# Weight splits moved to VectorE beside the shared units, attention moved beside routed units 16 to 47

## The edit

`A0`, the unit beside which attention starts, goes from 5 to 16, so attention runs beside routed units 16 to 47. POOL splits pieces 0 to 27 before the loop and none in it. Pieces 28 to 71 are split by DVE at the end of iterations 0 to 15, by the counts in `SPLITS`; SyncE loads them and stores them, and between these transfers it stores the decays and products and spreads the products (iterations 4 to 11) and clears the whole output (iteration 12). POOL adds each finished sequence into the cleared output, every fourth unit from 21 to 49, where before two were stored plainly and six added at every second unit from 38.

```diff
--- before.py
+++ after.py
@@ -33,15 +33,15 @@
 NU = NS + NR
 
 
-
-A0 = 5
-EARLY = (NS - A0) // NC
-
-ADD_AT = A0 + NT + 1
+A0 = NS
+PIECES = 8
+
+
+SPLIT = 28
+SPLITS = (3, 1, 3, 2, 1, 4) + (3,) * (NS - 6)
 
 MU = 4
 MC = -(-NR // MU)
-PIECES = 8
 PW = 512
 LN_EPS = 1e-5
 NORM_EPS = 1e-12
@@ -209,6 +209,7 @@
         gathered = sems("gathered0", "gathered1")
 
         raw_in, w_stored = sems("raw_in0", "raw_in1"), sems("w_stored0", "w_stored1")
+        later_in, later_stored = sems("later_in0", "later_in1"), sems("later_stored0", "later_stored1")
         w_cast, w_split, b1_in, b2_in = sems("w_cast", "w_split", "b1_in", "b2_in")
         w_in = [sem(f"w_in{q}") for q in range(PIECES)]
 
@@ -224,7 +225,7 @@
         kp_ready, qs_ready, vp_ready, y_ps, kvst_ps, stmp_done, S_half, S_ready = sems(
             "kp_ready", "qs_ready", "vp_ready", "y_ps", "kvst_ps", "stmp_done", "S_half", "S_ready")
         yT_ready, out_ps, res_done = sems("yT_ready", "out_ps", "res_done")
-        summed, out_stored = sems("summed", "out_stored")
+        summed = sem("summed")
 
         def states_before(t):
             return (NC - 1) * (t // NC) + min(t % NC, NC - 1)
@@ -235,6 +236,17 @@
         def wait(eng, signal, count):
             if count > 0:
                 eng.wait_ge(signal, count)
+
+        def piece_of(n):
+            e, q = divmod(n, PIECES)
+            if q < PIECES // 2:
+                return w_all[e, :, 0:KD * FF].rearrange("p (k f) -> p k f", k=KD)[:, :, q * U:(q + 1) * U]
+            return w_all[e, :, q * PW:(q + 1) * PW]
+
+        def raw_part(n):
+            if n % PIECES < PIECES // 2:
+                return raw[n % 2][:, :].rearrange("p (k f) -> p k f", k=KD)
+            return raw[n % 2][:, :]
 
         def tile_of(i):
             t = i - A0
@@ -278,22 +290,47 @@
                     store_xn(j + 2)
                 store_rec(j)
 
-            sp.wait_ge(rT_cleared, 1)
-            sp.dma_start(decay_d.rearrange("(g r) t -> r g t", g=NG), rTs.rearrange("p (g t) -> p g t", g=NG))\
-                .then_inc(rows_stored, 16)
-            sp.wait_ge(PT_ready, NG)
-            sp.dma_start(prod_d.rearrange("(g r) t -> r g t", g=NG), PTs.rearrange("p (g t) -> p g t", g=NG))\
-                .then_inc(rows_stored, 16)
-            sp.wait_ge(rows_stored, 32)
+            def load_piece(n):
+                if n < PIECES * (NE + 1):
+                    wait(sp, w_split, n - 1)
+                    sp.dma_start(raw_part(n), piece_of(n)).then_inc(later_in[n % 2], 16)
+
             of_head = prod_d.rearrange("(n k) t -> k n t", k=H)
             to_head = rec_d.rearrange("n (h r) w -> h n r w", r=DK)
-            for a in range(KD):
-                for h in range(HH):
-                    sp.dma_start(to_head[h][:, :, R_P + a * P:R_P + (a + 1) * P],
-                                 of_head[a * HH + h].unsqueeze(1).broadcast_to([NT, DK, P])).then_inc(prod_spread, 16)
-            sp.wait_ge(h_ps, 4 * (A0 + 2))
-            sp.dma_start(out_tiles[:, NC * EARLY:NT, :], zeros[:, 0, :].unsqueeze(1).broadcast_to(
-                [P, NT - NC * EARLY, D])).then_inc(out_cleared, 16)
+            heads = [(a, h) for a in range(KD) for h in range(HH)]
+            load_piece(SPLIT)
+            load_piece(SPLIT + 1)
+            n = SPLIT
+            for i, pieces in enumerate(SPLITS):
+                if i == 1:
+                    sp.wait_ge(rT_cleared, 1)
+                    sp.dma_start(decay_d.rearrange("(g r) t -> r g t", g=NG), rTs.rearrange("p (g t) -> p g t", g=NG))\
+                        .then_inc(rows_stored, 16)
+                    sp.wait_ge(PT_ready, NG)
+                    sp.dma_start(prod_d.rearrange("(g r) t -> r g t", g=NG), PTs.rearrange("p (g t) -> p g t", g=NG))\
+                        .then_inc(rows_stored, 16)
+                for _ in range(pieces):
+                    sp.wait_ge(w_split, n + 1)
+                    sp.dma_start(wsp[(n - PIECES) // PIECES, n % PIECES], hl[n % 2][:, :].bitcast(F32)).then_inc(
+                        later_stored[n % 2], 16)
+                    load_piece(n + 2)
+                    n += 1
+                if i == 4:
+                    sp.wait_ge(rows_stored, 32)
+                if 4 <= i < 12:
+                    for a, h in heads[2 * (i - 4):2 * (i - 3)]:
+                        sp.dma_start(to_head[h][:, :, R_P + a * P:R_P + (a + 1) * P],
+                                     of_head[a * HH + h].unsqueeze(1).broadcast_to([NT, DK, P])).then_inc(
+                            prod_spread, 16)
+                if i == 12:
+                    sp.dma_start(out_tiles[:, :, :], zeros[:, 0, :].unsqueeze(1).broadcast_to([P, NT, D])).then_inc(
+                        out_cleared, 16)
+
+            def piece_ready(n):
+                if n + PIECES < SPLIT:
+                    sp.wait_ge(w_stored[n % 2], 16 * (n // 2 + 1))
+                else:
+                    sp.wait_ge(later_stored[n % 2], 16 * ((n + PIECES - SPLIT) // 2 + 1))
 
 
 
@@ -305,14 +342,14 @@
                     first = sp.value_load(run_first[0:1, e - 2:e - 1], min_val=4 * NS + 1, max_val=4 * NU - 7)
                 for q in range(PIECES // 2):
                     n = (e - 1) * PIECES + q
-                    sp.wait_ge(w_stored[n % 2], 16 * (n // 2 + 1))
+                    piece_ready(n)
                     sp.wait_ge(h_ps, first + q)
                     sp.dma_start(wf[:, q, :].bitcast(F32), wsp[e - 1, q]).then_inc(w_in[q], 16)
                 sp.wait_ge(gelu_done, KF * done)
                 sp.dma_start(b1f[:, :], b1[e]).then_inc(b1_in, 16)
                 for q in range(PIECES // 2, PIECES):
                     n = (e - 1) * PIECES + q
-                    sp.wait_ge(w_stored[n % 2], 16 * (n // 2 + 1))
+                    piece_ready(n)
                     sp.wait_ge(o_ps, first + q - PIECES // 2)
                     sp.dma_start(wf[:, q, :].bitcast(F32), wsp[e - 1, q]).then_inc(w_in[q], 16)
                 if e == 1:
@@ -322,21 +359,14 @@
                 sp.dma_start(b2f[:, :], b2[e:e + 1, :].broadcast_to([P, D])).then_inc(b2_in, 16)
 
             sp.wait_ge(added, 32 * NR)
-            sp.wait_ge(summed, 16 * (B - EARLY))
+            sp.wait_ge(summed, 16 * B)
 
         @block.gpsimd
         def _(pool):
             def load_raw(n):
-                if n >= PIECES * (NE + 1):
-                    return
-                e, q = divmod(n, PIECES)
-                wait(pool, w_split, n - 1)
-                if q < PIECES // 2:
-                    of, to = w_all[e, :, 0:KD * FF].rearrange("p (k f) -> p k f", k=KD)[:, :, q * U:(q + 1) * U], raw[
-                        n % 2][:, :].rearrange("p (k f) -> p k f", k=KD)
-                else:
-                    of, to = w_all[e, :, q * PW:(q + 1) * PW], raw[n % 2][:, :]
-                pool.dma_start(to, of).then_inc(raw_in[n % 2], 16)
+                if n < SPLIT:
+                    wait(pool, w_split, n - 1)
+                    pool.dma_start(raw_part(n), piece_of(n)).then_inc(raw_in[n % 2], 16)
 
             def split(n):
                 load_raw(n + 1)
@@ -391,21 +421,15 @@
 
             def add_sequence(b):
                 pool.wait_ge(res_done, NC * (b + 1))
-                if b < EARLY:
-                    pool.dma_start(out_tiles[:, NC * b:NC * (b + 1), :], res[:, NC * b:NC * (b + 1), :]).then_inc(
-                        out_stored, 16)
-                    return
                 pool.wait_ge(out_cleared, 16)
-                wait(pool, added, 32 * (ADD_AT + 2 * (b - EARLY) - 1 - NS))
+                wait(pool, added, 32 * (A0 + NC * (b + 1) - NS))
                 pool.dma_start(out_tiles[:, NC * b:NC * (b + 1), :], res[:, NC * b:NC * (b + 1), :],
                                accum_op=ALU.add).then_inc(summed, 16)
 
             def add_rows(k):
                 pool.wait_ge(y_ready, 2 * (k + 1))
                 wait(pool, added, 32 * k)
-                wait(pool, summed, 16 * min(max(0, (NS + 1 + k - ADD_AT) // 2 + 1), B - EARLY))
-                if k == 0:
-                    pool.wait_ge(out_stored, 16 * EARLY)
+                wait(pool, summed, 16 * max(0, min(B, (NS + k - A0) // NC)))
                 for h in range(2):
                     pool.indirect_dma_start(out[:, :], id_of(k, h), yb[k % 2][:, h, :], None, bounds_check=TOK - 1, oob_is_err=False,
                                             compute_op=ALU.add)\
@@ -413,11 +437,11 @@
 
             pool.iota(row_no[:, :], [[P, NT + 2]], base=0, channel_multiplier=1).then_inc(numbered, 1)
             load_raw(0)
-            for n in range(3 * PIECES):
+            for n in range(SPLIT):
                 split(n)
             pool.wait_ge(pad_stored, 32)
             pool.wait_ge(kp_cleared, 2)
-            tile, piece = 0, 3 * PIECES
+            tile = 0
             for i in range(NU + 1):
                 if NS <= i + 2 < NU:
                     gather(i + 2)
@@ -435,18 +459,11 @@
```

(26 more changed lines are left out.)

## What the kernel has to compute

```python
x = L0_attn_x                       # (8, 512, 256)
xn = _layernorm(x, axis=-1)
x = x + _L0_attn_ref(xn, ...) + _L0_ffn_ref(xn, ...)

# attention, per head of 16 features
k = k / jnp.maximum(norm(k), EPS); k_bar = k.mean(axis=-1)
rho = (1.0 - sigmoid(W_lambda * k_bar + b_lambda)) * sigmoid(W_gamma * k_bar + b_gamma)
S = r * S + (1.0 - r) * einsum('bhv,bhk->bhvk', v_t, k_t)
y_t = einsum('bhv,bhvk->bhk', q_t, S)            # then out @ Wo.T

# feed-forward: 256 -> 1024 -> 256
h = gelu(x @ w1.T + b1);  out = h @ w2.T + b2
shared_out + sum over 8 experts of we * _ffn(xf, w1, b1, w2, b2)   # we from the top 2 of 8
```

## The kernel as it stood

| | before |
|---|---|
| median of 3 runs | 1018.4 us (1017.88 to 1019.73) |
| profiled execution | 1008.63 us |
| its span | 1006.7 us |
| PE / DVE / POOL / ACT busy | 891.1 / 664.0 / 627.2 / 444.3 us |
| granted TensorE clock, mean | 0.951 |

### One profiled run, no edit

How to read it: one execution, slowest core, us unless ns; L and a number is a source line. 1 busy time by engine, 2 the same in 40 slices (tenths; PEclk the granted TensorE clock), 3 DMA queues, 4 the chain that set the end, 5 groups by cost and what they waited for, 6 DMA issues and landing times. The chain is left out here.

```text
span 1006.7 us, 20795 instructions
## 1 busy us (share of the span) xinstructions
PE 891.1 (89%) x8228; PEld 851.1 (85%) x8228; DVE 664.0 (66%) x922; ACT 444.3 (44%) x878; POOL 627.2 (62%) x603
## 2 busy tenths in 40 slices
PE   2888769909799988899989899999999999999995
PEld 2778769809688888899889889999999999999995
DVE  6555368828569778889988888888786333433331
ACT  4657555323234243353434434445443445444441
POOL 4366577328687788778888887446464445645433
PEclk9999979959798998999999999999999999999998
DMA  9999976855945658977898868556666473555320
GB/s 316 188 343 358 373 257 215 235 186 152 272 113 139 213 115 196 340 267 249 277 314 278 287 216 262 198 172 190 244 194 183 84 203 63 79 150 133 59 31 1
DMA packets 98511, 204.94 MB, mean 204 GB/s; under 512 B 23840, under 2 KB 62256, under 8 KB 94320
## 3 DMA queue, kind: packets, MB, share of 16 engines
q0 software_dynamic: 35776, 75.42, 28.9%
q1 hardware_dynamic: 47920, 68.67, 22.5%
q10 hardware_dynamic: 14720, 59.52, 16.2%
HBM read 132.37 MB, written 77.22 MB: 208 GB/s over the span
## 5 line engine op out<-in xcount | busy, mean ns | idle before, releaser
L626 PE MATMUL ps_low<-xT_hi,wf 128*128 128x256 f32 x880 | 254.6, 289 | 10.5 <-DMA b1f<-b 6.3
L730 PE MATMUL ps_o<-wf,g_hi 128*128 128x256 f32 x880 | 256.8, 292 | 0.8 <-DVE yb L1044 0.8
L565 ACT ACTIVATE g_sb<-ps_low,b1f 128x256 f32<-128x256 f32 x440 | 181.5, 473 | 170.5 <-PE ps_low L628 169.8
L731 PE MATMUL ps_o<-wf,g_hi 128*128 128x256 f32 x880 | 251.2, 286 | 0.0
L732 PE MATMUL ps_o<-wf,g_lo 128*128 128x256 f32 x880 | 250.7, 285 | 0.0
L627 PE MATMUL ps_low<-xT_lo,wf 128*128 128x256 f32 x880 | 249.9, 284 | 0.0
L410 POOL DMA_INDIRECT out<-yb,meta_all x78 | 138.2, 1772 | 179.3 <-DVE yb L1047 113.2
L628 PE MATMUL ps_low<-xT_hi,wf 128*128 128x256 f32 x880 | 249.8, 284 | 0.0
L626 PEld LDWEIGHTS ps_low<-xT_hi,wf 128*128 128x128 f32 x880 | 170.2, 193 | 14.5 <-DMA b1f<-b 7.6
L730 PEld LDWEIGHTS ps_o<-wf,g_hi 128*128 128x128 f32 x880 | 169.9, 193 | 5.7 <-DVE yb L1044 1.0
L627 PEld LDWEIGHTS ps_low<-xT_lo,wf 128*128 128x128 f32 x880 | 170.3, 193 | 0.0
(11 more groups left out here) (171 smaller groups left out, 1406.8 us busy)
## 6 DMA issues: line engine op xcount, KB each, us to landing
wsp<-hl POOLq DMA_DIRECT2D x64, 512.0 KB, 5.7
mem<-decay_d ACTq DMA_DIRECT2D x32, 1024.0 KB, 6.3
wf<-wsp SPq DMA_DIRECT2D x64, 512.0 KB, 6.3
rec<-rec_d ACTq DMA_DIRECT2D x32, 640.0 KB, 8.6
raw<-w_all POOLq DMA_DIRECT2D x72, 256.0 KB, 6.5
rec_d<-mem SPq DMA_DIRECT2D x8, 2048.0 KB, 8.7
res<-x SPq DMA_DIRECT2D x8, 512.0 KB, 10.2
xs<-g_sb SPq DMA_DIRECT2D x8, 512.0 KB, 7.8
```

Of the source, the lines that this page charges most:

```text
L565: act.activation(g_sb[:, j, :], low[:, j // 2, (j % 2) * U:(j % 2 + 1) * U], ACT.Gelu_apprx_tanh, bias=b1f[:, j:j + 1]).then_inc(gelu_done, 1)
L626: pe.matmul(dst, lh, rh, start=(k == 0), stop=False)
L730: pe.matmul(dst, g_hi[p][:, j, own], wh, start=(j == 0 and m == 0), stop=False)
L731: pe.matmul(dst, g_hi[p][:, j, own], wl, start=False, stop=False)
```

## A guess before measuring

TensorE was taken to bound the loop of 55 units, unevenly. Terms -27 - 55 + 15 + 10 + 15 = -42 us took 1018.4 to about 976; it took 974 us, between 948 and 1002.

## On the chip

Slower: a run takes 0.57% more time than it did.

| | before | after |
|---|---|---|
| median of 4 runs | 1018.14 us (1016.72 to 1019.73) | 1024.04 us (1021.77 to 1026.11) |
| ratio, with its 95% interval | | 1.0057 [1.0031, 1.0083] |
| span of the profiled execution | 1006.7 us | 1019.8 us |
| PE / DVE / POOL / ACT busy | 891.1 / 664.0 / 627.2 / 444.3 us | 886.9 / 662.6 / 477.8 / 445.4 us |
| granted TensorE clock, mean | 0.951 | 0.947 |

The changed kernel is slower by 0.57%. The medians differ by 5.9 us, the two profiled spans by 13.1 us, because the profiled execution of the kernel before (1008.63 us) was 9.5 us faster than its median; what follows takes the spans apart.

A forecast was written before the change was run, and what follows sets the result against it.

The forecast's parts named there:

- the price of a split burst: Plain units from 5 on, 11 units: a burst of some 9 us makes a unit about 13.3 instead of 11.9 us, +15.
- their early finish: Spreads of the products: moving attention to units 16 to 47 lets them finish early, so the 202 to 229 us hole goes, -27.
- Attention without splits on POOL: Units with attention: the 20.2 slow units of 18.3 us each become 15.6 us ones, -55 us.
- The hole before the first tile: 202 to 229 us: TensorE waits 26.5 us for ScalarE, itself behind the wait for spread products; claimed to go, -27.
- The first routed unit: Unit 16: SyncE can fetch the first expert only after the last store, a new wait of about 15 us.
- The first five units: Units before 5, already 14.4 us each, also hold routing arithmetic beside DVE's new pieces: +10 us.
- The feared way to end slower: All 32 attention units stay slow from routed adds, 86 us instead of 55, time about 1030 us; slower by over 0.2%: 0.05.

## Looking back

### Why the prediction was wrong

The forecast was about 974 us, faster by 4%; the kernel took 1024.04 us, slower by 0.57% than 1018.14 us.

**The main cause.** VectorE's new splits wait for raw weights whose loads are late, because these loads run beside the spreads of the products and the scatters of the routing table. TensorE then waits for the operand that VectorE makes after the splits: 58.0 us from 190 to 392 us. The eleven units from the start of unit 5 to that of unit 16 took 201.7 us, where eleven plain units of the kernel before take 132.4 us: +69.3 us. Taking the neighbours away, one after the other, shows it. Without the scatters the same stretch took 176.1 us; with the spreads also held until the last piece it took 139.8 us, with the splits, the buffers and VectorE's code unchanged. So about 26 us belong to the scatters and about 36 us to the spreads. The 7 us that are left lie in one unit, of 22.6 us, beside the clearing of the output; the other ten took 11.7 us each, so no cost of the splits themselves is seen. These are single profiled executions, and how the 62 us part between the two depends on the order in which they are taken away.

The loads show the same. From 205 to 280 us a 256 KB load landed after 14.2 us in the mean (median 14.8), without the scatters after 7.5 us (median 8.1), and without both after 4.3 us (median, 205 to 300 us).

**The step that failed** is the price of a split burst. The prediction took it as one load of about 6.5 us behind two splits, 13.3 us a unit and +15 us for eleven. The term was +69, not +15; its error of 54 us is more than the miss of 50 us. The 6.5 us was the median over the whole kernel before. In the changed kernel the median over all 44 of VectorE's loads is 6.9 us, near it, but the loads that VectorE stood on beside spreads and scatters took 14.0 to 21.1 us: in iterations 5 to 7 it waited 13.3, 15.9 and 14.3 us for the third piece, in iterations 8 to 13 still 7.6 to 12.3 us, and a unit took up to 27 us.

The prediction did not count the spreads as traffic: it booked their early finish as a gain only. Nor did it see that the change packs the scatters together. In the kernel before, POOL's splits and attention stand between them and they take from 229 to 374 us; in the changed kernel all 64 run from 202 to 285 us. What this packing alone costs no run shows. The kernel before already showed later loads beside either: the median was 9.4 us beside 16 spreads (150 to 202 us) and 7.3 us beside the 64 scatters (229 to 380 us).

**The steps that held.** Attention without splits on POOL costs 15.6 us a unit: measured 504.1 / 32 = 15.8, at 99% busy and a clock of 1.00. The hole before the first tile went. Together they were forecast at -82 us and gave -77.2. The first routed unit, whose weights SyncE fetches only after it has stored the last piece, was forecast at +15 us and gave +17.7 (TensorE waited 13.8 us for that load). The mechanism is right; the 15 us was worked out from no row, so its nearness is in part luck. The first five units were forecast at +10 us, also from no row, and gave +2.7.

**The feared way to end slower** was attention units that stay at 18.3 us because of the routed adds. That is not what happened with the splits on VectorE, where they took 15.8 us. The price that the prediction gave this rival, about 1030 us, does not follow from its own terms either: 86 us on top of its sum of 976 are 1062 us. But it has a true core: with attention moved and the splits left on POOL, the kernel took 1017.31 us, a ratio of 0.9984 [0.9942, 1.0027] to the kernel before. There TensorE waited 33.4 us for the first gather, which POOL issued late, and 38.0 us for POOL's attention products. In this order of POOL's work, relieving it was necessary; the cost of where the splits went ate the gain.

**What was not the main cause.** VectorE's added work: the 44 splits keep it busy for 49.7 us, but it was busy for only 87 of the 202 us in the slow stretch. Its total did not even grow, 662.6 us against 664.0 us before, as other operations of it grew shorter (its 128 scans from 1322 to 1211 ns in the mean) while POOL had fewer vector operations; no run tested why. Standing behind the spreads in SyncE's queue: with the spreads issued from ScalarE's queue the kernel took 1031.37 us, and the waits for raw were 129.5 us instead of 122.6 us. And the loads of the kernel before, which go through POOL's own queue, landed late beside the spreads too, as said. What the stores of the split pieces, 512 KB each, cost the loads behind them in SyncE's queue no run shows.

**The depth of buffering** is part of it: with four pairs of buffers instead of two the kernel took 1000.85 us, 0.9833 [0.9729, 0.9937] of the kernel before, and the eleven units took 178.1 us instead of 201.7. But 96.3 of the 122.6 us of waits for raw stayed. This gain and the 62 us are not to be added, as both come out of the same waits.

The Trainium skill, "DMA: Bandwidth & Descriptors", section Specifications, says that transfers need at least 512 B for full rate and that smaller ones are read, modified and written. The scatters' elements are 8 bytes. The trace agrees that the rate is lost, though most of the loss is in the transfers beside the small ones: the same stretch, 205 to 275 us, moved 130 GB/s with the scatters and 196 GB/s without, at a DMA share of 0.76 and 0.70. Which mechanism inside the DMA engines makes that loss no run here shows.

### What to carry to other kernels

Work moved to an idle engine brings its loads along: price it with the landing time of its transfers beside the neighbours that they will have, not with a median over the whole kernel. An engine that is 43% busy but works in order still stops the bottleneck if it stands on a load ahead of the operand that the bottleneck needs, so put such operands first or load further ahead. When a change also moves background transfers, count them as a cost where they land, not only as a gain where they left.

### What the runs showed of the hardware that was not expected

Small scatters cost much more than their own share of the engines. In the changed kernel from 205 to 280 us the queue that carried POOL's 58 scatters took 2.6% of the 16 engines. Yet raw loads in SyncE's queue landed after 14.8 us instead of 8.1 us (means 14.2 and 7.5). Queues by packets, MB and share, then issues:

```profile
q1 hardware_dynamic: 6459, 8.81, 67.3%
q0 software_dynamic: 1838, 0.06, 2.6%
...
raw<-w_all SPq DMA_DIRECT2D x9, 256.0 KB, 14.8
rec_d<-prod_d SPq DMA_DIRECT2D x4, 256.0 KB, 14.0
rows_d<-meta,slots POOLq DMA_INDIRECT x58, 7.6
```

The slowdown does not appear under the queue that causes it, but as longer packet times in the others. Without the scatters the same 75 us show for q1:

```profile
q1 hardware_dynamic: 9541, 13.24, 61.1%
```

The packets are alike in size (8.81 MB / 6459 and 13.24 MB / 9541, both some 1.4 KB). But each took 125 ns beside the scatters and 77 ns without them (the share of 16 engines over 75 us, by the packets), and the queue moved 0.17 and 0.29 MB for each us of all 16 engines' time. With neither scatters nor spreads, from 205 to 300 us, it was 0.34 MB, with larger packets:

```profile
q1 hardware_dynamic: 8565, 19.34, 59.8%
```

How densely the scatters come, or what they meet, matters as well. With attention moved and the splits left on POOL, the 62 scatters from 205 to 330 us had hardly any spreads beside them, and the median of raw loads there, in POOL's queue, was 6.8 us. No run parts the two.
